# Other lags and order of the stages in a graph network's first convolution and first layer, and eight node buffers in place of four

### What does this kernel compute?

```python
def _sage_conv(x, src, dst, Wl, Wr, b, n_nodes):
    msgs = x[src]
    agg = jax.ops.segment_sum(msgs, dst, num_segments=n_nodes)
    cnt = jax.ops.segment_sum(jnp.ones((src.shape[0],), x.dtype), dst, num_segments=n_nodes)
    agg = agg / jnp.maximum(cnt, 1.0)[:, None]
    return agg @ Wl + x @ Wr + b

def _L1_gnn_ref(x, edge_index, edge_features, We1, be1, We2, be2, Wn1, bn1, Wn2, bn2):
    edge_weights = jax.nn.silu(edge_features @ We1 + be1) @ We2 + be2
    messages = x[src] * edge_weights
    agg = jax.ops.segment_sum(messages, dst, num_segments=x.shape[0])
    out = jax.nn.silu(agg @ Wn1 + bn1) @ Wn2 + bn2
    return x + out

h = jnp.maximum(_layernorm(x, axis=-1), 0.0)
x = x + _L0_gnn_ref(h, edge_index, ...)     # two _sage_conv, relu between them
h = jnp.maximum(_layernorm(x, axis=-1), 0.0)
x = x + _L1_gnn_ref(h, edge_index, edge_attr_50, ...)
```

### What was edited?

In `first_convolution` the node rows `xn` get eight buffers (four blocks' pairs) in place of four; the load of `x` is split from that of the mask, moves to lag 1 and waits for the normalisation of four blocks before; the statistics and the square root go from lag 3 to lag 2, and every engine's list gets another order. In `first_layer` most lags grow by one to three, the loads and stores are split into more stages, and the lists get another order. The operations, their sizes and their number stay the same.

```diff
--- before.py
+++ after.py
@@ -781,7 +781,7 @@
             got_src = sem4("c1_got_src")
             got_dst = sem4("c1_got_dst")
             mask_landed = sem2("c1_mask_landed")
-            x_landed = sem4("c1_x_landed")
+            x_landed = [sem(f"c1_x_landed_{n}") for n in range(8)]
             stats_done = sem("c1_stats_done")
             std_ready = sem("c1_std_ready")
             scale_done = sem("c1_scale_done")
@@ -813,7 +813,7 @@
                 xs = tile("xs", [P, 4, J, XT_W])
                 xd = tile("xd", [P, 4, J, XT_W])
                 mask = tile("mask", [P, 2, ROWS], BF16)
-                xn = tile("xn", [P, 4, J, D])
+                xn = tile("xn", [P, 8, J, D])
                 stats = tile("stats", [P, 2, 8, 6])
                 std = tile("std", [P, 2, 16])
                 scale = tile("scale", [P, 2, 16])
@@ -830,12 +830,14 @@
                 with nc.Block() as block:
                     @block.sync
                     def _(sp):
-                        def load(g, k, s, first):
+                        def load_mask(g, k, s, first):
                             if not first:
                                 wait_on_sync(sp, scanned, g - 1)
                             sp.dma_start(mask[:, s, :], mask_row(g)).then_inc(mask_landed[s], 16)
-                            if not first:
-                                sp.wait_ge(node_normed, g - 1)
+
+                        def load_x(g, k, s, first):
+                            if not first:
+                                sp.wait_ge(node_normed, g - 3)
                             for n in range(2):
                                 sp.dma_start(xn[:, 2 * s + n, :, :].rearrange("p j d -> p (j d)"),
                                              block_rows(ins["x"], 2 * g + n)).then_inc(x_landed[2 * s + n], 16)
@@ -852,7 +854,7 @@
                                 sp.wait_ge(node_done[n], g + 1)
                                 sp.dma_start(block_rows(y1_table, 2 * g + n, EDGES), yn[:, 2 * s + n, :]
                                              ).then_inc(node_stored[2 * s + n], 16)
-                        ring_loop(sp, NG, 4, [(3, store_x), (2, half(load)), (6, half(store_y))])
+                        ring_loop(sp, NG, 4, [(1, load_x), (3, half(load_mask)), (6, half(store_y)), (2, store_x)])
                         all_landed(sp, x_stored, NG)
                         all_landed(sp, y_stored, NG)
                         all_landed(sp, node_stored, NB)
@@ -879,8 +881,8 @@
                             dve.wait_ge(got_dst[s], 16 * J * (k + 1))
                             measure_rows(dve, stats[:, c], xd[:, s], 2)
                             for n in range(2):
-                                dve.wait_ge(x_landed[2 * c + n], 16 * (2 * k + s // 2 + 1))
-                                last = measure_rows(dve, stats[:, c], xn[:, 2 * c + n], 4 + 2 * n)
+                                dve.wait_ge(x_landed[2 * s + n], 16 * (k + 1))
+                                last = measure_rows(dve, stats[:, c], xn[:, 2 * s + n], 4 + 2 * n)
                             last.then_inc(stats_done, 1)
 
                         def evict(g, k, s, first):
@@ -932,7 +934,7 @@
                                 dve.wait_ge(dst_turned, g - 1)
                             norm_apply_dve(dve, hd[:, c], xd[:, s], scale[:, c, J:2 * J], shift[:, c, J:2 * J]
                                            ).then_inc(dst_normed, 1)
-                        ring_loop(dve, NG, 4, [(3, measure), (5, half(evict)), (3, factors), (3, normalise), (4, half(scan))])
+                        ring_loop(dve, NG, 4, [(3, factors), (3, normalise), (4, half(scan)), (2, measure), (5, half(evict))])
                         dve.wait_ge(saved, NG)
                         dve.tensor_tensor(is_end[:, :, :], own_row_of[:, :, :], place_of[:, :, :], ALU.is_equal
                                           ).then_inc(vec, 1)
@@ -994,10 +996,10 @@
                                     act.wait_ge(node_turned[n], g - 1)
                             for n in range(2):
                                 c = slice((2 + n) * J, (3 + n) * J)
-                                last = norm_apply(act, hn[:, 2 * h + n], xn[:, 2 * h + n], scale[:, h, c],
+                                last = norm_apply(act, hn[:, 2 * h + n], xn[:, 2 * s + n], scale[:, h, c],
                                                   shift[:, h, c])
                             last.then_inc(node_normed, 1)
-                        ring_loop(act, NG, 4, [(3, save), (3, half(root)), (3, normalise), (4, half(copy_turned)), (0, index)])
+                        ring_loop(act, NG, 4, [(3, normalise), (4, half(copy_turned)), (2, save), (2, half(root)), (0, index)])
 
                     @block.tensor
                     def _(pe):
@@ -1034,7 +1036,7 @@
                                     pe.wait_ge(node_done[n], g)
                                 products(pe, psum[6 + n], hn_t[:, 2 * s + n, :], weights["L0_gnn_W1r"][:, :]
                                          ).then_inc(node_mm[n], 1)
-                        ring_loop(pe, NG, 4, [(5, half(multiply)), (4, half(turn))])
+                        ring_loop(pe, NG, 4, [(4, half(turn)), (5, half(multiply))])
                 end_phase()
 
         def products(pe, bank, left, right):
@@ -1405,10 +1407,12 @@
                             sp.dma_start(attr[:, s, :, :], sorted_edges[bass.ds(g * ROWS + 1, ROWS), D:D + EDIM]
                                          .rearrange("(p j) c -> p j c", j=J)).then_inc(attr_landed[s], 16)
 
-                        def load_xh(g, k, s, first):
+                        def load_mask(g, k, s, first):
                             if not first:
                                 wait_on_sync(sp, scanned, g - 3)
                             sp.dma_start(mask[:, s, :], mask_row(g)).then_inc(mask_landed[s], 16)
+
+                        def load_xh(g, k, s, first):
                             if not first:
                                 sp.wait_ge(x_done, g - 3)
                             sp.dma_start(xh[:, s, :], block_rows(xh_own, g)).then_inc(xh_landed[s], 16)
@@ -1436,11 +1440,14 @@
                                 sp.wait_ge(node_x_done, 2 * g + n + 1)
                                 sp.dma_start(block_rows(x3_table, 2 * g + n, EDGES), x3[:, i, :]
                                              ).then_inc(node_x_stored[2 * s + n], 16)
+
+                        def store_out(g, k, s, first):
                             for n in range(2):
                                 i = 2 * (s % 2) + n
                                 sp.wait_ge(node_out, 2 * g + n + 1)
                                 sp.dma_start(block_rows(out, 2 * g + n), on[:, i, :]).then_inc(node_o_stored[2 * s + n], 16)
-                        ring_loop(sp, NG, 4, [(4, load_xn), (2, load_xh), (0, load_attr), (7, store), (8, store_x3)])
+                        ring_loop(sp, NG, 4, [(0, load_attr), (3, load_mask), (4, load_xh), (8, store), (10, store_out), (9, store_x3),
+                                              (5, load_xn)])
                         all_landed(sp, x_stored, NG)
                         all_landed(sp, h_stored, NG)
                         all_landed(sp, node_h_stored, NB)
@@ -1473,7 +1480,7 @@
                                                  16 * (k + (1 if s >= 2 else 0)))
                                 pool.tensor_tensor(jd(on[:, i, :]), jd(x3[:, i, :]), across(rows["L3_gnn_bout"][:, :]),
                                                    ALU.add).then_inc(node_out, 1)
-                        ring_loop(pool, NG, 4, [(2, fetch), (4, add_bias), (7, add_out)])
+                        ring_loop(pool, NG, 4, [(2, fetch), (10, add_out), (6, add_bias)])
 
                     @block.vector
                     def _(dve):
@@ -1539,8 +1546,8 @@
                                 dve.scalar_tensor_tensor(x3[:, i, :], x3[:, i, :], 0.0, flat(xn[:, 2 * s + m]), ALU.max,
                                                          ALU.add).then_inc(node_x_done, 1)
                             return finish
-                        ring_loop(dve, NG, 4, [(6, factors), (7, node_finish(0)), (7, node_finish(1)), (5, add),
-                                               (3, message)])
+                        ring_loop(dve, NG, 4, [(8, factors), (9, node_finish(0)), (7, add), (9, node_finish(1)),
+                                               (4, message)])
 
                     @block.scalar
                     def _(act):
@@ -1599,8 +1606,8 @@
                                     act.wait_ge(node_mm, 2 * (g - 1) + m + 1)
                                 act.activation(hn_t[:, m, :], psum[6][:, :], ACT.Copy).then_inc(node_copied, 1)
                             return copy
-                        ring_loop(act, NG, 4, [(6, normalise), (2, silu_hidden), (1, copy_attr), (3, edge_weight),
```

(9 more changed lines are left out.)

### What did one profiled run look like?

One profiled execution on the slowest core, in us unless ns is written; L12 is line 12 of the kernel. 1 busy time (PEld: TensorE's weight loads), 2 busy tenths in 40 slices (PEclk: granted clock), 3 DMA queues, 4 the chain that ended last, 5 costly groups with the idle time before them and its releaser, 6 DMA issues. The chain is left out here.

```text
span 4016.3 us, 62195 instructions
## 1 busy us (share of the span) xinstructions
PE 2685.5 (67%) x13260; PEld 2062.2 (51%) x13260; DVE 2814.7 (70%) x6864; ACT 1852.5 (46%) x4372; POOL 2535.9 (63%) x2374
## 2 busy tenths in 40 slices
PE   4666305666666777767777774888885998980554
PEld 1333105565566777745555553666663555550443
DVE  7877415655556999967778785888885776766554
ACT  0444215555554666647777773444443555550000
POOL 0455326655546888847777773777775777760677
PEclk9888757777777888878888886998897999995555
DMA  0788995656556999967777774777775555542554
GB/s 19 196 219 216 142 54 164 173 177 175 166 182 232 344 342 344 347 211 239 248 254 238 243 254 152 254 265 258 265 265 166 158 161 165 159 148 33 167 159 131
DMA packets 719683, 811.80 MB, mean 202 GB/s; under 512 B 239080, under 2 KB 434078, under 8 KB 719596
## 3 DMA queue, kind: packets, MB, share of 16 engines
q1 hardware_dynamic: 625292, 660.32, 55.6%
q0 software_dynamic: 69056, 150.30, 12.1%
q10 hardware_dynamic: 25248, 0.20, 0.6%
HBM read 440.93 MB, written 395.29 MB: 208 GB/s over the span
## 5 line engine op out<-in xcount | busy, mean ns | idle before, releaser
L236 POOL DMA_INDIRECT l_hs<-h_table,l_idx x392 | 405.0, 1033 | 278.7 <-PE bank L228 111.0
L236 POOL DMA_INDIRECT c_xs<-x_table,c_idx_a x196 | 184.9, 943 | 280.7 <-issue 114.2
L2557 POOL DMA_INDIRECT out<-l_o,l_row x196 | 216.5, 1105 | 163.5 <-DVE l_o L2600 106.7
L584 POOL DMA_INDIRECT sorted_edges<-sort_edge_in,sort_place_u x196 | 193.8, 989 | 176.1 <-DMA sort_edge_in<-edge_rows 105.7
L1026 PE MATMUL bank<-w_L_gnn_W1l,c_sums 128*128 128x128 f32 x392 | 134.7, 446 | 242.1 <-issue 187.9
L1855 POOL DMA_INDIRECT out<-l_ot,l_out_idx x196 | 223.0, 1138 | 67.5 <-issue 57.3
L236 POOL DMA_INDIRECT c_ys<-y_table,c_idx x196 | 202.3, 1032 | 98.7 <-issue 49.1
L2157 POOL DMA_INDIRECT by_source<-sc_line,sc_place_u x196 | 213.6, 1090 | 69.9 <-issue 67.5
L1026 PEld LDWEIGHTS bank<-w_L_gnn_W1l,c_sums 128*128 128x128 f32 x392 | 109.7, 328 | 252.6 <-issue 252.2
L236 POOL DMA_INDIRECT sc_xs<-x_table,sc_idx x196 | 188.1, 960 | 77.8 <-issue 60.5
L236 POOL DMA_INDIRECT c_xd<-x_table,c_idx_b x196 | 185.7, 947 | 59.8 <-issue 59.4
(11 more groups left out here) (346 smaller groups left out, 9514.4 us busy)
## 6 DMA issues: line engine op xcount, KB each, us to landing
c_xn<-x SPq DMA_DIRECT2D x196, 256.0 KB, 6.4
x_table<-l_x SPq DMA_DIRECT2D x147, 256.0 KB, 4.3
x_table<-x SPq DMA_DIRECT2D x49, 512.0 KB
y_table<-c_yn SPq DMA_DIRECT2D x98, 256.0 KB, 5.0
c_yn<-y_table SPq DMA_DIRECT2D x98, 256.0 KB, 5.9
h_table<-c_hn SPq DMA_DIRECT2D x98, 256.0 KB, 6.9
x_bare<-c_xhn SPq DMA_DIRECT2D x98, 256.0 KB
l_xn<-x_bare SPq DMA_DIRECT2D x98, 256.0 KB, 2.8
```

The costliest lines, as they stand in the source:

```text
L236: pool.indirect_dma_start(into[:, s, j, :], None, table_ap, bass.IndirectOffsetOnAxis(ap=idx[:, s, j:j + 1], axis=0)).then_inc(done, 16)
L584: pool.indirect_dma_start(sorted_edges, bass.IndirectOffsetOnAxis(ap=place_u[:, s, a:a + 1], axis=0), edge_in[:, s, a, :], None).then_inc( ...
L2557: pool.indirect_dma_start(out, bass.IndirectOffsetOnAxis(ap=row[:, s, j:j + 1], axis=0), o[:, s % 2, j, :], None).then_inc(written[s % 2], 16)
```

### How long did it take before?

| | |
|---|---|
| median time | 4019.67 us |
| profiled execution | 4018.0 us, span 4016.3 us |
| busy share of the span | TensorE 67%, VectorE 70%, ScalarE 46%, GpSimd 63% |
| HBM traffic over the span | 208 GB/s |
| first_convolution, steady stretch | 31 steps in 400 us |
| first_layer, steady stretch | 33 steps in 450 us |
| first_convolution, its L1026 matmuls | from 597.3 to 1217.1 us |
| first_layer, its L1536 additions | from 1807.7 to 2459.5 us |

### Did it help?

Faster: a run takes 2.4% less time than it did.

The changed kernel took 3927.72 us, the median of 4 runs (3919.16 to 3930.24), beside 4020.89 us before it in the same comparison: a ratio of 0.9759, 95% interval 0.9738 to 0.978. The profiled execution took 3926.4 us, span 3924.7 us.

The account below looks back on a forecast made before the run. It took a ring of waits through the node load to bound the convolution, and hand-overs inside an iteration to hold up the layer. The sum was 4020 - 95 - 59 = 3866 us, likeliest 3875, range 3820 to 3955 us.

Parts of the forecast that it names:

- 95 were forecast: First convolution: the step falls from 12.9 to 10.9 us; 49 steps save 2.0 us each, some 95 us.
- 59 were to be gained: First layer: 49 steps save about 1.4 us each, 69 us, less some 10 us for fill and drain.
- VectorE's 4.2 us a step in front of the node statistics: First convolution: VectorE idle 129.4 us, 4.2 us a step, until the node rows land.
- The ring over the node load: First convolution: node load queued behind a mask load that waits for VectorE's scan; claimed to bound the 12.9 us step.
- the new use of results of the iteration before: First convolution: turn, scan, factors and multiply use the previous iteration's results, helping break the waits; no separate size given.
- GpSimd's eight gathers: First convolution after the change: gathers at (0.945 + 0.30) us each, 10.0 us, should bound the step.
- The 0.9 us estimated for the waits ahead of a block's first gather: First convolution, GpSimd: added to 10.0 us of gathers, giving a 10.9 us step.
- The prediction's way to a slower kernel: Both stages: late rows stop VectorE, layer scan stretched; 1 us more per step, near 4110 us; slower by over 0.3%: 0.07.
- hand-overs inside an iteration that the new lags lift: First layer: TensorE's 82.4 us wait for VectorE's additions and GpSimd's 83.3 us before its gathers would be lifted.
- Its scan was to stay near 2976 ns: First layer: VectorE stands little lower than GpSimd's about 12.2 us a step, as its scan takes 2976 ns.
- The other way to a slower kernel that was named: First layer: scan stretched further as GpSimd's additions meet it; part of the case near 4110 us, slower chance 0.07.
- 10 us for the two more lags: First layer: fill and drain of two more lags give back some 10 us of the 69 us saved.

### Why the prediction came out as it did

The time of 3927.7 us lay in the range of 3820 to 3955, but by luck, through two errors that partly cancelled: the convolution gained 139 us where 95 were forecast, and the first layer lost 46 us where 59 were to be gained.

**What bounded the convolution: the step that failed.** The prediction took VectorE's 4.2 us a step in front of the node statistics as the wait that sets the step, and the joint load of mask and node rows as its cause. With eight buffers and the split load alone the kernel took 4025.5 us beside 4029.1: next to nothing gained, and the 4.2 us stood as 4.3 us ahead of VectorE's first eviction. The main cause of the measured gain is the place of VectorE's evictions. Before, they stood between TensorE's products and the factors that ScalarE's normalising needs, and so closed a ring that every step had to go round once: ScalarE's normalising and copies, TensorE's products, VectorE's evictions, VectorE's factors. One turn took 13.4 us at a granted TensorE clock of 0.54 during the products and the next 12.0 us at 0.72; the mean of 12.9 us is the whole step. With the evictions moved to the end of the list, and nothing else, the kernel took 3920.7 us beside 4030.6, and the convolution took 110.3 us less, of the 139.2 us that the whole change takes off it. The ring over the node load, which the prediction named, ran through the same evictions and was about as long, so neither could be seen behind the other, and the move shortened both. Once the evictions were out, the load mattered: with both, 3898.7 us and a convolution of 519.7 us, beside 517.9 us with all that the change does there. The prediction did name the new use of results of the iteration before, but did not price this ring.

The Trainium skill (Perfetto Trace Analysis, Optimization Strategy) says that a gap that repeats on the engine that should be saturated can mean too little room for the next tile, as in too few buffers. VectorE was not saturated here, and the kernel with the split load and eight buffers shows that this was not what set the step: the gap moved and the time stayed. With the evictions moved as well, the same split load and buffers took 27 us off the convolution (546.8 to 519.7 us); which of the two did it was not tried apart.

**What bounds the convolution now: right, a term mis-sized.** GpSimd's eight gathers set the step, as forecast. The 0.9 us estimated for the waits ahead of a block's first gather measured nothing: 0.30 us lies before it, as before every other. The step is 10.0 us, not 10.9 (49 steps of 2.0 us are 98 us, which the prediction wrote as some 95), and 49 times 0.9 is 44 us, which is the difference between 139 and 95. The prediction's way to a slower kernel had late rows stop VectorE in every step, and they did, for 2.0 us a step at the destination rows, but not GpSimd, so it cost nothing.

**The layer: the step that failed.** The prediction said that the waits of TensorE and GpSimd were hand-overs inside an iteration that the new lags lift. It followed where results are used and left out where a buffer has to come free. TensorE's product for the hidden rows of a block has one PSUM bank, and waits for ScalarE's Silu of the block before; the new lists put that Silu into the same iteration, behind 3.2 us of normalising and a 1.3 us table load. TensorE waited 3.8 us a step there with the turn of the nodes queued behind, and the layer grew from 720.0 to 766.2 us. With only that product moved behind the first turn of nodes, the layer took 676.2 us; with only the Silu moved ahead of the normalising, 655.8 us. With the layer left as it had been, it took 720.1 us beside the new convolution.

**VectorE in the layer: failed.** Its scan was to stay near 2976 ns; it fell to 1284 ns, because it no longer met GpSimd's additions: in the step at 2000 us after the change they end at 2010.2 us and the scan begins at 2012.4. Some of the stretching moved to VectorE's second node addition, the one that reads two SBUF tiles, from 814 to 1476 ns in the mean. The other way to a slower kernel that was named, a scan stretched further, did not come; the layer's loss came from the order of TensorE's product and ScalarE's Silu.

**Fill and drain.** The prediction charged 10 us for the two more lags. Nothing run here isolates this.

### What carries over to other kernels?

A wait ahead of an instruction tells what came last, not what bounds the step: follow the ring until it closes, and ask what a second ring of nearly the same length would do once the first is gone. Here a wait of 0.9 us a step behind the large one of 4.2 us gave the second ring away. When stages are put into another order, check each single buffer as well as each result: the writer's next use and the reader's release are a hand-over too, and should not share an iteration with a long stage ahead of the reader. One list changed at a time shows which order matters; here one stage's place on VectorE brought 110 us, and one stage's place on TensorE, or on ScalarE, another 90 to 110 us.

### What did the runs show of the hardware?

VectorE instructions that read two tiles in SBUF stood still while GpSimd's additions ran, for several of them in a row. Timeline of the kernel with TensorE's product later, one step:

```profile
1910.86 0.67 DVE L1543 TENSOR_TENSOR l_x<-bank,c 128x512 f32<-128x512 f32 x1
1911.56 4.99 DVE L1546 SCALAR_TENSOR_TENSOR l_x<-l_x,l_xn 128x512 f32<-128x512 f32 x1
1916.47 0.68 DVE L1492 SCALAR_TENSOR_TENSOR l_msg_t<-bank,l_ew_t 128x512 f32<-128x512 f32 x1
```

```profile
1909.83 2.49 POOL L1481 TENSOR_TENSOR l_on<-l_x,b_L_gnn_bout 128x512 f32<-128x512 f32 x2
1912.28 1.26 POOL L1467 TENSOR_TENSOR l_xh<-l_xh,b_L_gnn_bn 128x512 f32<-128x512 f32 x1
1913.51 2.49 POOL L1471 TENSOR_TENSOR l_xn<-l_xn,k 128x512 f32<-128x512 f32 x2
1916.32 1.06 POOL L236 DMA_INDIRECT l_hs<-h_table,l_idx  x1 [0.33 <-issue]
```

The addition at 1911.56, of 691 ns where nothing met it, ended at 1916.55, 0.55 us after the last of GpSimd's five additions. Those kept their 1.26 us each. The addition just before it, which reads PSUM and one SBUF tile, took 0.67 us although GpSimd was adding too. The layer's scan, with both inputs in SBUF, did the same in the kernel before:

```profile
2101.70 2.48 POOL L1474 TENSOR_TENSOR l_on<-l_x,b_L_gnn_bout 128x512 f32<-128x512 f32 x2
...
2102.85 2.42 DVE L1492 TENSOR_TENSOR_SCAN l_sums<-l_mask,l_sums,l_msg_t 128x512 f32<-128x512 bf16 x1 [0.20 <-DVE l_msg_t L1485]
```

It ended 1.09 us after GpSimd's last addition and had a mean of 2976 ns; after the change, begun behind the additions, it measured 1284 ns. This agrees with the Trainium skill (SBUF — State Buffer, Who interferes with whom), which says that a VectorE instruction with two SBUF inputs contends with a GpSimd instruction that reads SBUF, and one with at most one SBUF input, outside the modes that use two ports, does not. The waiting lasts through a whole run of GpSimd instructions: up to 6060 ns for this addition in that kernel, and up to 7875 ns for the scan in the kernel before.
